# Scores ahead of the mask in the second half step, gathers four tiles ahead, and sines behind the first batches in an attention and mixture-of-experts layer

**Trace summary.** One profiled execution on the slowest core, in us unless ns is written; L12 is line 12 of the kernel. 1 busy time (PEld: TensorE's weight loads), 2 busy tenths in 40 slices (PEclk: granted clock), 3 DMA queues, 4 the chain that ended last, 5 costly groups with the idle time before them and its releaser, 6 DMA issues.

```text
span 933.1 us, 17914 instructions
## 1 busy us (share of the span) xinstructions
PE 762.4 (82%) x5188; PEld 335.5 (36%) x5189; DVE 540.2 (58%) x1199; ACT 535.0 (57%) x705; POOL 490.0 (53%) x384
## 2 busy tenths in 40 slices
PE   5679999999999999999999958624988778887800
PEld 2311222222222222222222206523877667776700
DVE  5586776777777677767776217694333233333357
ACT  4616877878787777877787675422323233333315
POOL 3653646455554645455464605055656566676562
PEclk8957999999999999999999988555999899999955
DMA  5733652222222232222222123200111111112144
GB/s 177 241 106 125 239 167 63 77 71 64 73 61 74 58 80 65 67 71 63 74 58 68 30 64 101 64 0 23 42 42 45 42 42 42 42 48 39 38 143 135
DMA packets 56124, 72.85 MB, mean 78 GB/s; under 512 B 14010, under 2 KB 37050, under 8 KB 55706
## 3 DMA queue, kind: packets, MB, share of 16 engines
q1 hardware_dynamic: 50106, 60.48, 22.7%
q0 software_dynamic: 5120, 10.50, 4.3%
q10 hardware_dynamic: 864, 1.45, 0.5%
HBM read 36.77 MB, written 18.58 MB: 59 GB/s over the span
## 4 chain that ended last, share of the span: by engine, by line
PE 57%; DVE 14%; issue 9%; DMA 9%; POOL 5%; ACT 3%; SPq 2%; DVEq 0%; ACTq 0%; POOLq 0%
PE bank L483 14%; PE bank L505 12%; PE bank L509 10%; PE bank L628 7%; DVE neg_max L1016 6%; DMA v_all<-first_norm,arena 5%; PE bank L641 4%; PE bank L421 4%; POOL v_all L903 3%; PE bank L429 2%; DVE wgate L1236 2%; POOL expert_rows L920 2%; DVE arena L1167 1%; PE bank L613 1%; ACT arena L768 1%
## 5 line engine op out<-in xcount | busy, mean ns | idle before, releaser
L1016 DVE TENSOR_REDUCE neg_max<-bank 128x1 f32<-128x512 f32 x512 | 324.2, 684 | 138.9 <-PE bank L421 130.9
L736 ACT ACTIVATE arena<-bank 128x1024 f32<-128x1024 f32 x256 | 262.3, 1025 | 123.2 <-PE bank L509 120.0
L421 PE MATMUL bank<-arena 48*128 48x512 bf16 x512 | 183.5, 401 | 8.4 <-DVE neg_max L1016 3.3
L847 POOL TENSOR_TENSOR l_buf<-e_buf,l_buf 128x1024 f32<-128x1024 f32 x32 | 75.3, 2354 | 203.7 <-ACT e_buf L701 203.7
L505 PE MATMUL bank<-mask,fold 128*64 128x512 f16 x1024 | 161.1, 395 | 1.7 <-DMA arena<-m_parts 1.7
L509 PE MATMUL bank<-arena 50*128 50x512 bf16 x512 | 155.8, 385 | 0.0
L628 PE MATMUL bank<-e_buf,arena 128*128 128x256 f16 x960 | 124.1, 282 | 20.6 <-DVE e_buf L1201 10.5
L483 PE MATMUL bank<-arena,v_cur 128*9 128x512 f32 x1024 | 133.9, 594 | 4.8 <-ACT o_sb L749 1.2
L1207 DVE SCALAR_TENSOR_TENSOR mask<-bank,mask 128x512 f32<-128x512 f32 x80 | 55.3, 691 | 132.6 <-ACT mask L801 132.6
L920 POOL DMA_INDIRECT expert_rows<-l_buf,arena x80 | 79.2, 990 | 69.8 <-ACT l_buf L793 51.1
L628 PEld LDWEIGHTS bank<-e_buf,arena 128*128 x960 | 94.0, 101 | 40.0 <-issue 27.2
(11 more groups left out here) (178 smaller groups left out, 735.0 us busy)
## 6 DMA issues: line engine op xcount, KB each, us to landing
mask<-arena SPq DMA_DIRECT2D x128, 128.0 KB, 2.3
arena<-qk_parts SPq DMA_DIRECT2D x62, 96.0 KB
wup<-expert_rows SPq DMA_DIRECT2D x16, 256.0 KB, 3.2
arena<-qk_parts SPq DMA_DIRECT2D x62, 64.0 KB
qk_parts<-arena SPq DMA_DIRECT2D x4, 768.0 KB, 4.0
qk_parts<-wup SPq DMA_DIRECT2D x4, 768.0 KB, 5.9
head_outputs<-o_sb SPq DMA_DIRECT2D x128, 18.0 KB
arena<-qk_parts SPq DMA_DIRECT2D x66, 32.0 KB
```

The source lines that it names most:

```text
L421: mm(sm[c % 2], qs[r][0:MROW, b * L + c * P:b * L + (c + 1) * P], ks[r][0:MROW, b * L:(b + 1) * L], start=True, stop=True).then_inc(S["sm_ ...
L736: A(probs[kc][:, half * 1024:(half + 1) * 1024], st[half][:], ACT.Exp, scale=TPMS).then_inc(S["exp_done"], 1)
L847: nc.gpsimd.tensor_tensor(l_buf[:], e_buf[par][:], l_buf[:], ALU.subtract).then_inc(S["mask_sub"], 1)
L1016: V.tensor_reduce(neg_max[:, r, c16:c16 + 1], sm[c16 % 2], AX.X, ALU.max, negate=True).then_inc(S["sm_done"], 1)
```

**Starting point.**

| what | value |
| --- | --- |
| median of three runs | 939.83 us |
| profiled execution: its time, its span | 934.91 us, 933.1 us |
| busy over the span | PE 82%, DVE 58%, ACT 57%, POOL 53% |
| 100 to 520 us (attention) | PE 411.7 us busy, DVE 298.6, ACT 330.7, POOL 222.0; granted clock 1.00 |
| 650 to 890 us (experts) | PE 197.3 us busy, DVE 77.4, ACT 78.0, POOL 149.6; granted clock 0.98 |
| indirect DMA issues on POOL | gathers L903 78.2 us for 80, scatters L920 79.2 us for 80 |
| chain that ended last | PE 57%, DVE 14%, issue 9%, DMA 9% (gathers 5%), POOL 5%, ACT 3% |

**Computes.**

```python
Q, K, V = (x @ Wq + bq), (x @ Wk + bk), (x @ Wv + bv)      # split into 16 heads
scores = einsum('bhqd,bhkd->bhqk', Q, K) / sqrt(8)
pq, pk = pos_q + phase[:, 0], pos_k + phase[:, 1]
pz = (pos_q + pos_k) * 0.5 + phase[:, 2]
val = sin(pq) * cos(pk) + sin(pk) * cos(pz) + sin(pz) * cos(pq) - threshold
mask = sigmoid(val / (temperature + 1e-6))                 # head x 512 x 512
attn = softmax(scores + 0.3 * log(mask + 1e-6))
x = layernorm(x + (attn @ V) @ Wo + bo)
w = softmax(top2(x @ wg.T + bg))                           # 8 experts
for e in range(8):
    g, u = x @ Wgate[e].T, x @ Wup[e].T
    out += (silu(g) * u) @ Wdown[e].T * w[:, e]
return layernorm(x + out)
```

**Modification.** In each attention step the second half issues its two score matmuls, with the two chunks between them, ahead of its four mask matmuls. The mask argument of steps 1 and 2 is issued before the second half, not behind it. Gathers and their indices run four tiles ahead instead of three. In the first stage, the sines stand behind the fourth batch's first pass on ScalarE, with the table for them loaded at the start, and VectorE makes the factors behind the remainders of three batches. The first two logarithm pairs stand behind the exponentials of the second mask window. The load for unit 1 is split into two halves, each behind the stores that it needs.

```diff
-AHEAD = 3
+AHEAD = 4
@@ SyncE, first stage
-            for i in range(4):
-                sp.wait_ge(s2["parts_stored"][i], 32)
-            load_qk(1, 0, 1)
+            for half in range(2):
+                for b in (2 * half, 2 * half + 1):
+                    sp.wait_ge(s2["parts_stored"][b], 32)
+                load_part(1, 0, 1, 2 * half, 2 * half + 2, s2["qk_first"][2 + half])
@@ TensorE, ahead of attention
                 s_chunk(0, k // 4, k % 4, k)
-                if k in (5, 10):
-                    first_arg(k // 5 + 3)
-            pe.wait_ge(S["val_used"], 6)
             pe.wait_ge(S["fold_ready"], 1)
+            pe.wait_ge(S["val_used"], 4)
             turn_max(0, 0)
-            pe.wait_ge(s2["qk_loaded"][1], QK_LOADS)
             for k in range(16):
+                if k % 8 == 0:
+                    pe.wait_ge(s2["qk_first"][2 + k // 8], QK_LOADS)
                 s_chunk(1, k // 4, k % 4, 16 + k)
+                if k == 4:
+                    pe.wait_ge(S["mt_used"], 1)
+                if k in (4, 9):
+                    first_arg(4 + k // 9)
@@ TensorE, attention
+            def add_mask(half, r, kc, first):
+                for i in range(2):
+                    for a in range(2):
+                        last = mm(st[half][64 * a:64 * a + 64, i * L:(i + 1) * L], fold[:],
+                                  mk[r // 2][:, a, kc, :], start=first, stop=not first)
+                if not first:
+                    last.then_inc(S["st_ready"], 1)
+
+            def scores(half, r, r2, kc, u, last_s, first):
+                for i in range(2):
+                    b = 2 * half + i
+                    last = mm(st[half][:, i * L:(i + 1) * L], ks[r][:, b * L + kc * P:b * L + (kc + 1) * P],
+                              qs[r][:, b * L:(b + 1) * L], start=first, stop=not first)
+                    if i == 1 and not first:
+                        last.then_inc(S["st_ready"], 1)
+                    if not last_s:
+                        s_chunk(r2, kc, b, 16 * (u + 2) + 4 * kc + b)
...
-                        for half in range(2):
-                            wait(pe, S["exp_done"], 2 * n + half - 1)
-                            (4 mask matmuls, then 2 score matmuls with a chunk behind each)
-                            if half:
-                                continue
-                            (turn_max where kc == 0; sums)
-                        (mask_arg where kc is 1 or 2)
+                        wait(pe, S["exp_done"], 2 * n - 1)
+                        add_mask(0, r, kc, True)
+                        scores(0, r, r2, kc, u, last_s, False)
+                        (turn_max where kc == 0; sums; mask_arg where kc is 1 or 2)
+                        wait(pe, S["exp_done"], 2 * n)
+                        scores(1, r, r2, kc, u, last_s, True)
+                        add_mask(1, r, kc, False)
@@ ScalarE, first stage
-            act.wait_ge(S["trig_ready"], 1)
-            A(sn[:], ang[:], ACT.Sin)
-            A(cs[:], aby[:], ACT.Sin, bias=bias[:, 0:1], scale=-1.0).then_inc(S["sincos_ready"], 1)
-            nc.scalar.preload_act_table_set("natural_log_exp_and_others")
+            def sines():
+                (the four lines above)
+            nc.scalar.preload_act_table_set("trig_and_small")
+            act.wait_ge(S["bias_ready"], 1)
             part0(0)
             for b in range(1, B):
                 part0(b)
+                if b == 3:
+                    sines()
                 part1(b - 1)
                 if b in (5, 6):
                     mask_exp(b - 5, 0, 0, b - 5)
             part1(B - 1)
-            for w in range(3):
-                for i in range(2) if w else ():
-                    mask_exp(2 * w + i, w, w % 2, i)
-                if w < 2:
-                    for k in range(2):
-                        mask_ln(w, w, k)
+            mask_exp(2, 1, 1, 0)
+            mask_exp(3, 1, 1, 1)
+            for w in range(2):
+                for k in range(2):
+                    mask_ln(w, w, k)
+            for v in (4, 5):
+                mask_exp(v, 2, 0, v % 2)
@@ VectorE, first stage
+            for b in range(3):
+                rest(b)
             dve.wait_ge(S["sincos_ready"], 1)
             (the factors)
-            for b in range(4):
-                rest(b)
+            rest(3)
             take_v(0)
```

More of the change, by code:

```diff
@@ L215, in build @@
         misc = banks[3][:, 512:1024]
-        names = """ipack_loaded rows_loaded consts_loaded weights_loaded wq_ready part0_ready expert_w_loaded trig_ready sincos_ready
+        names = """ipack_loaded rows_loaded consts_loaded weights_loaded wq_ready part0_ready expert_w_loaded bias_ready trig_ready sincos_ready
         factors_ready proj_ready v_ready v_used r1_ready split_done xbo_ready
@@ L230, in build @@
         s2 = {n: [sem(f"{n}{i}") for i in range(k)] for n, k in
-              (("x_loaded", B), ("parts_stored", 4), ("qk_first", 2), ("qk_loaded", 4), ("m_loaded", 4), ("fac_loaded", 2), ("mask_loaded", 2),
+              (("x_loaded", B), ("parts_stored", 4), ("qk_first", 4), ("qk_loaded", 4), ("m_loaded", 4), ("fac_loaded", 2), ("mask_loaded", 2),
                ("o_stored", 2), ("oT_loaded", 2), ("xs_loaded", XR), ("yg_loaded", 4), ("y_scattered", XR))}
@@ L497, in attend @@
                             if not last_s:
-                                pe.wait_ge(s2["qk_loaded"][r2], QK_LOADS * (g + (2 if r == 3 else 1)))
+                                pe.wait_ge(s2["qk_loaded"][r2], QK_LOADS * (g + 1))
                         if kc % 2 == 0:
                             pe.wait_ge(s2["mask_loaded"][kc // 2], 64 * (2 * g + r // 2 + 1))
-                        for half in range(2):
-                            wait(pe, S["exp_done"], 2 * n + half - 1)
[L503 to L515, removed]
-                            if half:
-                                continue
[L518 to L526, removed]
@@ new lines, in attend @@
+                        wait(pe, S["exp_done"], 2 * n - 1)
+                        add_mask(0, r, kc, True)
+                        scores(0, r, r2, kc, u, last_s, False)
+                        if kc == 0 and not (peeled and u == NU - 1):
+                            wait(pe, S["val_used"], 6 + 2 * u) if not (peeled and u > NU - 4) else None
+                            turn_max((r + 1) % 4, u + 1)
+                        if not (peeled and n < 2):
+                            pn = (kc + 2) % 4
+                            pr = r if kc >= 2 else r - 1
+                            if pn == 0 and pr % 2 == 0:
+                                pe.wait_ge(S["v_cur_ready"], 2 * g + (pr // 2) + 1)
+                            sums((((pr // 2) % 2), pr % 2), pn, n - 2, 4 * g + pr)
@@ L701, in mask_ln @@
                     A(e_buf[par][:], e_buf[par][:], ACT.Ln, bias=bias[:, 4:5], scale=1e-6).then_inc(S["ln_done"], 1)
-            act.wait_ge(S["trig_ready"], 1)
-            A(sn[:], ang[:], ACT.Sin)
-            A(cs[:], aby[:], ACT.Sin, bias=bias[:, 0:1], scale=-1.0).then_inc(S["sincos_ready"], 1)
-            nc.scalar.preload_act_table_set("natural_log_exp_and_others")
+            def sines():
+                act.wait_ge(S["trig_ready"], 1)
+                A(sn[:], ang[:], ACT.Sin)
+                A(cs[:], aby[:], ACT.Sin, bias=bias[:, 0:1], scale=-1.0).then_inc(S["sincos_ready"], 1)
+                nc.scalar.preload_act_table_set("natural_log_exp_and_others")
+            nc.scalar.preload_act_table_set("trig_and_small")
+            act.wait_ge(S["bias_ready"], 1)
             part0(0)
@@ L962, in _ @@
             V.tensor_tensor(bias[:, 3:4], tmp1[:, 1:2], tt[:, 0:1], ALU.mult)
-            link(V.tensor_scalar(bqs[:], bqk[:, 0:1], RS, None, ALU.mult))
+            V.tensor_scalar(bqs[:], bqk[:, 0:1], RS, None, ALU.mult).then_inc(S["bias_ready"], 1)
+            dve.wait_ge(S["bias_ready"], 1)
             for i in range(3):
@@ L975, in _ @@
             V.tensor_copy(tmp1[:, 2:3], tmp1[:, 1:2]).then_inc(S["trig_ready"], 1)
[L976 to L995, removed]
             def take_v(b):
@@ L1025, in split_max @@
                                 ).then_inc(S["mt_used"], 1)
-            for b in range(4):
+            for b in range(3):
                 rest(b)
+            dve.wait_ge(S["sincos_ready"], 1)
+            cb, sbb = pos[:, 3, :], pos[:, 4, :]
+            V.tensor_copy(fk[:, 0, :], cs[:, 1, :])
+            V.tensor_copy(gq[:, 0, :], sn[:, 0, :])
+            V.tensor_tensor(fk[:, 1, :], sn[:, 1, :], cb, ALU.mult)
+            V.tensor_copy(gq[:, 1, :], cs[:, 2, :])
+            V.scalar_tensor_tensor(fk[:, 2, :], sn[:, 1, :], -1.0, sbb, ALU.mult, ALU.mult)
+            V.tensor_copy(gq[:, 2, :], sn[:, 2, :])
+            V.tensor_copy(fk[:, 3, :], cb)
+            V.tensor_tensor(gq[:, 3, :], sn[:, 2, :], cs[:, 0, :], ALU.mult)
+            V.tensor_copy(fk[:, 4, :], sbb)
```

(8 more changed lines are left out.)

**Effect.** Change in run time: -7.2%.

The kernel after takes 870.49 us, the median of four runs (869.94 to 870.88), against 938.69 us (934.56 to 941.09) for the kernel before: a ratio of 0.9277, 95% interval 0.9242 to 0.9312. The profiled execution took 869.94 us, with a span of 868.0 us. That is 68 us less, where 36 us were predicted, and outside the range of 885 to 926 us.

What follows compares the result with a forecast made beforehand. It took VectorE's reductions holding TensorE in attention, and the experts' copy, scatter, gather, transpose loop, as bounds. 939.8 less 18 (attention), 18 (experts) and 2 (first stage) gave 901.8 us, stated as 903 us, range 885 to 926 us.

Steps and rivals of the forecast that it cites:

- the term of 18 us: Attention: scores first in the second half even the gaps between VectorE's chunk pairs, taken to save 18 us.
- Much of the 43.3 us is ordinary issue time: Attention: much of TensorE's 43.3 us of weight-load waits for VectorE at the chunk matmuls was called ordinary issue time.
- The 25.7 us of ScalarE's releases: Attention: ScalarE, 330.7 us busy in 420 us, would end the steps sooner or later; its releases already cost 25.7 us.
- the floor: Experts: GpSimd's issue of transfers, about 5.2 us a tile or 206 us for 40, against 240 us.
- Start and end keep part: 18 us: Experts: start and end keep part of the gain from gathers issued one tile earlier, leaving 18 us.
- a gain of 2 us: First stage: earlier remainders win at most 3.7 us, but factors and first store come later: 2 us net.
- The adverse case: Early mask argument waits and late factors add 50 us; with experts' 18 us, no attention gain: about 970 us; slower 0.07.

**Why the prediction was right in direction and wrong in size.**

**The main cause.** Two stages gained, each from one part of the change. With the old order of the attention step put back (the place of the mask argument with it, all else left as changed) the kernel took 899.3 us, 28.8 us more than the 870.5 us of the kernel after. With the gathers three tiles ahead again it took 906.1 us, 35.6 us more. Together they are 64.4 us of the 68.2 us between the medians, or of 65 us if the kernel before is taken from the same session as these runs (935.8 us).

**Attention: the mechanism was right, the term of 18 us too small.** The prediction had VectorE's row-maximum reductions get their chunks in pairs with unlike gaps, and the new order make the gaps nearly even. The runs bear it out. With reductions over half the columns the old order took 866.7 us and the new one 867.3 us, so the order is worth nothing once VectorE is fast; with full reductions it is worth 28.8 us.

The step that failed is how much of TensorE's 43.3 us of waits for these reductions was real: "Much of the 43.3 us is ordinary issue time", and ScalarE would end the steps. Scaled from the 113 steps of the stretch to all 128 these waits are 49 us, and attention shortened by 30.8 us. In the kernel before the reductions were 11.5% of the chain that ended last (the path followed back from the last instruction through what released each one), 48 us of 420, and ScalarE was not in it. In the kernel after they are gone from it, TensorE's own matmuls are 85% of it, and ScalarE is 4%, 16 us of 395, at one place that the prediction did not name: the product with V waits once a unit for the copy of finished outputs. The 25.7 us of ScalarE's releases, from which the prediction argued, are idle time of weight loads; the matmuls themselves have no row of waiting for ScalarE in that stretch. VectorE is no longer in the way, as halving its reductions gains only 1 us of attention more.

**A rival that fell.** In the new order the mask matmuls of two halves stand together, and eight take 0.98 us where two groups of four took 0.56 us each, which over 128 steps would be 18 us. The pair with short reductions shows nothing of it at the end: with the masks apart the kernel was not slower. TensorE was busy 15 us less with the masks together (372.5 against 387.2 us of 395), but waited 19.2 us for ScalarE's copies of outputs and not 7.8 us, so most of the saving went into another wait.

**Experts: the floor was right, and the step "Start and end keep part: 18 us" was wrong.** The prediction put GpSimd's issue at about 5.2 us a tile, 206 us for 40 tiles, against 240 us, which was the length of the stretch that it read and not of the stage. Measured, from the first transpose to the start of the last down-projection matmul, were 243.9 us before and 206.3 us after. The stage came out at the 206 us, and half of the 34 us was given away in the prediction without a row behind it. That start and end cost nothing is partly luck, though: GpSimd issued 144 of its 160 transfers in an unbroken row of 184.9 us (5.14 us a tile), and the other 21.4 us of the stage are start and end, about what the 16 other transfers would have taken in the row. TensorE is close behind GpSimd: it was busy 192.3 of the 206.3 us, and where it did not wait a tile took it 4.63 us. Which of the two holds the stage now was not tried.

The loop that bounded the stage before is from a tile's transpose to the transpose of rows gathered once a finished tile has been copied and scattered. With gathers AHEAD tiles in advance, GpSimd issues the gather for tile j + 1 + AHEAD only behind the scatter of tile j, and tile j is finished 4.2 us after the transpose of tile j + 2 starts. One turn of 11.9 us therefore covers AHEAD - 1 tiles: 6.0 us a tile at three (measured 5.96 us), 4.0 us at four, which is under the 5.16 us of GpSimd's issue (measured 5.01 us from transpose to transpose, as the first tiles are gathered ahead of the stage). With gathers two ahead the same rule gives 11.9 us a tile; measured were 12.9 us, and the kernel took 1178.6 us.

**First stage: a gain of 2 us was predicted, and the traces show a loss of 2.5 us.** The remainders start 3.4 us earlier, as foreseen. The prediction named the other side of it too, that the factors, and with them the first store, come later, but took it for the smaller: the store of batch 0 went out 5.0 us later, and ScalarE idled 8.0 us for a buffer that this store frees. Attention starts at 75.9 us, against 73.5 us before, and at 74.9 to 76.7 us in the six experiments, which all keep the new first stage. This part, with the split load and the moved logarithms, was not undone in a run of its own, so that its worth in the total time is read from traces alone.

**The adverse case** (the early mask argument waits 1.5 us in each of 32 units, and late factors hold the first store: about 970 us) was far off. The weight load of the mask argument does stand 0.86 us in each of 27 units for ScalarE's exponential, but its matmul has no wait of its own, and the same 0.86 us of idle weight load is seen beneath a product with V of 1.05 us with no engine to wait for. The late store is there, and the first stage lost 2.5 us.

**What to carry to other kernels.**

When two engines hand work over through two buffers, look at the spacing of the producer's bursts and not only at the busy shares: VectorE was busy 71% of attention and still held TensorE, since its chunks came four in a row and then none for over a microsecond. Putting independent work between the bursts was worth 3% of the kernel. For a ring with a prefetch distance, follow one item around: the time of the turn divided by the tiles that it covers, against the issue time of the engine that does the transfers, gives the pace at each distance. Put beside it what the consumer needs for an item when it never waits (here 4.63 us against 5.14 us), as it is the next limit, and take something off for start and end only with a row behind it. An idle row of the weight load is no idle row of the array: read the chain before calling an engine the limit. Moving work out of the way of a first stage can delay a store in the same queue that frees the next buffer.

**What the runs showed of the hardware.**

- Splitting a product that runs in four column groups costs it twice. The matmuls of two batches took 1.03 us and those of all four batches 1.04 us, and the kernel with the split took 976.0 us. The Trainium skill, page "TensorE: Matmul & The Clock Gate", section "Packing small matmuls — row/col tiling", says that outputs at different 32-partition offsets make matmuls run at the same time in one array; the trace agrees: eight matmuls in four groups took as long as four in two. It also shows that the empty places of a half-filled group are not given back.
- A regular wait can cost TensorE its clock. With gathers two ahead TensorE stood 5.4 us before a transpose, its granted clock in the next 6 us was 0.50, the lower of its levels (1.2 GHz), and 12 matmuls took 2.74 us and not 1.31 us. With three ahead the granted clock was 1.00 over 24 us of the kernel before, in which the longest wait before a transpose was 1.8 us. The Trainium skill has on the same page, section "What's actually happening", that the throttled state is the default and activity releases it; the trace agrees.
- One VectorE operation of the factors (128 x 320, f16 out of f32) took 2.41 us in the kernel after, against 0.48 us before. In the kernel after a GpSimd subtraction ran at the same time, and took 2.45 us where it takes 2.13 us otherwise. It is a single instance, and why it happened was not tried; it lies on the way to the late factors.
